# Four graph layers on eight cores: exponents of steps 11 to 13, the first columns of layer 3 and the last sums of layer 1 in another order

### What does this kernel compute?

```python
h = relu(layernorm(x)); x = x + dot_product_attention(h, adj)      # layer 0, one head
h = relu(layernorm(x)); x = x + multi_head_attention(h, adj)       # layer 1, 4 heads of 32, projection and bias
h = relu(layernorm(x)); x = x + gat_with_residual_and_elu(h, adj)  # layer 2
h = relu(layernorm(x)); x = x + gat(h, adj)                        # layer 3

# gat, per layer:
Wh = h @ W                          # layer 2: node weights before, layer norm behind
e = leaky_relu(s1[:, None] + s2[None, :], 0.2)     # s1 = Wh @ a1, s2 = Wh @ a2
alpha = softmax(where(adj > 0, e, -9e15), axis=-1)
out = alpha @ Wh                    # layer 2: out = elu(out + Wh)
```

### What does the change do?

`Z` and `ZM` of steps 11, 12 and 13 of both GAT layers now stand ahead of `AV` of step 7 and the division of the first half. No step's mask is on DVE any more. In layer 2 the first half's `ELU` and layer 3's `LN` and `NR` come some steps later, and `T`, `SC`, `SV`, `SB` and the first two `G` of layer 3, which stood among the last steps of layer 2, come behind its last `AV` and `OUT`. In layer 1 the sums of unit 6 come behind the last low parts, `SV` and `SB` of layer 2 behind the last step, and two `G` move ahead of layer 2's second `LN`. Fifteen matmuls of 128 columns (`FILL`) stand around the maxima row of layer 1's unit 1; they write columns that nobody reads.

```diff
--- before.py
+++ after.py
@@ -58,7 +58,8 @@
 DVE_LOW1 = (21, 22, 24, 25, 26, 28, 29, 30, 31)
 AW = 2 * (DH + 1)
 ACT_ROWS = ((2, 0),)
-DVE_MASK = ((2, 15), (3, 15))
+DVE_MASK = ()
+Z_AHEAD = (11, 12, 13)
 FUSED = (0, 1, 8, 9)
 Z_PLACES, P_PLACES = 12, 8
 S1_ROW0, S1_ROW1 = DK, 3 * DH
@@ -69,7 +70,7 @@
 
 L2_BEFORE = ((4, ("OT", 0)), (5, ("WO", 0)), (6, ("LN", 2, 0)), (8, ("ROOT", 2, 0), ("NR", 2, 0)),
              (9, ("T", 2, 0)), (10, ("V", 2, 0), ("SC", 2, 0)), (11, ("LN2", 0)), (12, ("ROOT2", 0)),
-             (16, ("SV", 2, 0)))
+             )
 
 
 def make_schedule():
@@ -150,7 +151,7 @@
         while waiting and (owed >= 1 or waiting[0][0] == "M"):
             item = waiting.pop(0)
             if item[0] == "M":
-                rows.append(item)
+                rows += [("FILL", 1, 4), item, ("FILL", 1, 11)] if item == ("M", 1, 1) else [item]
             else:
                 put(item)
             owed -= 1 if item[0] == "S1" else 0
@@ -159,20 +160,24 @@
         if s >= LAG and not opens:
             put(("AV", 1, s - LAG))
         put(*rows)
-        if s >= LAG and (s - LAG) % HT == HT - 1:
+        if s >= LAG and (s - LAG) % HT == HT - 1 and s - LAG != steps - HT - 1:
             put(("OUT", 1, (s - LAG) // HT))
+        if s == steps:
+            put(("OUT", 1, 2 * HEADS - 2))
         put(*beside[s])
-    put(("SB", 2, 0), ("WARM", 3), ("OT", 1), ("WARM", 3), *[("G", 2, 0, t, 0) for t in range(HT)], ("WO", 1), ("N2", 0))
+    put(("SV", 2, 0), ("WARM", 4), ("OT", 1), ("SB", 2, 0), ("WARM", 1), *[("G", 2, 0, t, 0) for t in range(HT)], ("WO", 1),
+        ("N2", 0), *[("G", 2, 1, t, 0) for t in range(2)])
 
 
     for layer in (2, 3):
         g = [[[("G", layer, hf, t, kh) for t in range(HT)] for kh in range(2)] for hf in range(2)]
         if layer == 2:
-            put(("LN", 2, 1), ("WARM", 12), ("NR", 2, 1), ("T", 2, 1), ("WARM", 3), *g[1][0][0:2], ("V", 2, 1))
-            put(("SC", 2, 1), ("SA", 2, 0), ("V2", 0), ("LN2", 1), *g[1][0][2:], ("WARM", 12), ("SV", 2, 1), ("SB", 2, 1))
+            put(("LN", 2, 1), ("WARM", 12), ("NR", 2, 1), ("T", 2, 1), ("WARM", 3), ("V", 2, 1), g[1][0][2])
+            put(("SC", 2, 1), ("SA", 2, 0), ("V2", 0), ("LN2", 1), g[1][0][3], ("WARM", 12), ("SV", 2, 1), ("SB", 2, 1))
             put(("WARM", 13), ("N2", 1), *g[0][1], ("V2", 1), ("C", 2, 0), ("CM", 2, 0), ("CB", 2, 0))
         else:
-            put(("ELU", 1), ("LN", 3, 1), ("V", 3, 0), ("WARM", 6), ("NR", 3, 1), ("T", 3, 1), ("WARM", 2), *g[0][0][2:])
+            put(("T", 3, 0), ("WARM", 2), ("SC", 3, 0), ("SV", 3, 0), ("SB", 3, 0), ("ELU", 1), ("LN", 3, 1), ("V", 3, 0),
+                ("WARM", 7), ("NR", 3, 1), ("T", 3, 1), ("WARM", 3), *g[0][0])
             put(*g[1][0][0:2], ("SC", 3, 1), ("SV", 3, 1), ("SB", 3, 1), g[1][0][2], *g[0][1], ("V", 3, 1), ("SA", 3, 0))
             put(("WARM", 1), ("C", 3, 0), ("CM", 3, 0), ("CB", 3, 0), g[1][0][3])
         steps = 2 * T
@@ -181,18 +186,18 @@
         for t in range(HT):
             beside[1 + t] += [("G", layer, 1, t, 1)]
         beside[HT + 1] += [("C", layer, 1)]
-        beside[HT + 2] += [("CM", layer, 8), ("CB", layer, 1)]
-        beside[HT + 3] += [("CM", layer, 9)]
+        beside[HT + 2] += [("CM", layer, T)] * (T in FUSED) + [("CB", layer, 1)]
+        beside[HT + 3] += [("CM", layer, T + 1)] * (T + 1 in FUSED)
         if layer == 2:
-            beside[T + 4] += [("ELU", 0)]
-            beside[T + 5] += [("LN", 3, 0), ("NR", 3, 0)]
-            beside[T + 6] += [("T", 3, 0)]
-            beside[T + 7] += [("SC", 3, 0)]
-            beside[T + 8] += [("SV", 3, 0)]
-            beside[T + 9] += [("SB", 3, 0), ("G", 3, 0, 0, 0), ("G", 3, 0, 1, 0)]
+            beside[T + 7] += [("ELU", 0)]
+            beside[T + 8] += [("LN", 3, 0), ("NR", 3, 0)]
         for s in range(steps + LAG):
             if s < steps:
-                put(*([("ZF", layer, s)] if s in FUSED else [("Z", layer, s), ("ZM", layer, s)]), ("EXP", layer, s))
+                if s not in Z_AHEAD:
+                    put(*([("ZF", layer, s)] if s in FUSED else [("Z", layer, s), ("ZM", layer, s)]))
+                put(("EXP", layer, s))
+            if s == T + LAG - 1:
+                put(*[item for ahead in Z_AHEAD for item in (("Z", layer, ahead), ("ZM", layer, ahead))])
             if s >= LAG:
                 put(("AV", layer, s - LAG))
             if s - LAG in (T - 1, 2 * T - 1):
@@ -807,9 +812,17 @@
                 for _ in range(products):
                     pe.matmul(bank[:, at], ident_b[:], mask_a[:, 0, 0:HALF], start=True, stop=True)
 
+            def keep_busy(unit, products):
+
+                for _ in range(products):
+                    pe.matmul(bank[:, acc1_bank(unit - 1), HALF - P:], ident_b[:], mask_a[:, 0, 0:P], start=False, stop=False,
+                              skip_group_check=True)
+
             for kind, *at in SCHEDULE:
                 if kind == "T":
                     transpose_rows(*at)
+                elif kind == "FILL":
+                    keep_busy(*at)
                 elif kind == "QK":
                     project_qk(*at)
                 elif kind == "V":
@@ -1193,6 +1206,8 @@
                 inverse = bank[:, acc1_bank(u), HT * AW:HT * AW + HT].unsqueeze(2)
                 dve.wait_ge(av_done, nth("AV", 1, u * HT + HT - 1))
                 dve.reciprocal(inverse, sums[:, :, 0, DH:DH + 1]).then_inc(rec1_s, 1)
+                if u == 2 * HEADS - 1:
+                    dve.wait_ge(o_ready, u)
                 dve.tensor_copy(o_sum[:], sums[:, :, 1, 0:DH]).then_inc(rec1_s, 1)
                 dve.wait_ge(rec1_s, 3 * u + 2)
                 dve.tensor_tensor(o_sum[:], sums[:, :, 0, 0:DH], o_sum[:], ALU.add).then_inc(rec1_s, 1)
```

### What does the profiler show before the change?

One profiled execution on the slowest core, in us unless ns is written; L12 is line 12 of the kernel. 1 busy time (PEld: TensorE's weight loads), 2 busy tenths in 40 slices (PEclk: granted clock), 3 DMA queues, 4 the chain that ended last, 5 costly groups with the idle time before them and its releaser, 6 DMA issues. The chain is left out here.

```text
span 233.7 us, 4985 instructions; the slowest of 8 cores (226.6 to 233.7 us)
## 1 busy us (share of the span) xinstructions
PE 201.1 (86%) x1735; PEld 135.5 (58%) x1735; DVE 177.7 (76%) x521; ACT 104.4 (45%) x157; POOL 113.7 (49%) x109
## 2 busy tenths in 40 slices
PE   6878899989997999988899796998897497797893
PEld 6644577675332435454465665574686395686883
DVE  2789972868796549778879999777979808979772
ACT  2274565333344335554556562322565414145741
POOL 4310564242719547868852665076484600207680
PEclk9999999999999569999999997999999758769998
DMA  5998000000212101000000000000000000000011
GB/s 123 265 334 242 9 3 0 3 3 11 53 34 55 51 22 49 6 3 0 4 3 0 0 3 3 0 3 1 0 0 3 0 0 3 3 0 0 1 46 45
DMA packets 8632, 8.08 MB, mean 35 GB/s; under 512 B 2208, under 2 KB 7584, under 8 KB 8608
## 3 DMA queue, kind: packets, MB, share of 16 engines
q1 hardware_dynamic: 8608, 7.76, 11.8%
HBM read 5.65 MB, written 0.52 MB: 26 GB/s over the span
## 5 line engine op out<-in xcount | busy, mean ns | idle before, releaser
L1392 POOL TENSOR_TENSOR p_lo<-p 128x1024 f16<-128x1024 f32 (+1 forms) x34 | 55.0, 1624 | 42.4 <-ACT p L906 42.2
L906 ACT ACTIVATE p<-bank 128x1024 f32<-128x1024 f32 (+1 forms) x48 | 42.2, 882 | 39.6 <-PE bank L639 25.6
L795 PE MATMUL bank<-v,adj_sb 128*128 128x129 f32 x256 | 37.1, 298 | 5.8 <-ACT adj_sb L926 4.8
L795 PEld LDWEIGHTS bank<-v,adj_sb 128*128 128x128 f32 x256 | 33.3, 206 | 8.2 <-issue 4.0
L1428 POOL TENSOR_TENSOR p<-p,mask_t 128x512 f32<-128x512 f32 x22 | 25.8, 1187 | 21.7 <-DVE p L1269 21.7
L1156 DVE CUSTOM_DVE_ANT_0 junk<-bank,mask_a 128x512 bf16<-128x512 f32 x40 | 26.3, 687 | 10.5 <-PE bank L597 8.8
L1156 DVE CUSTOM_DVE_ANT_0 junk<-bank,mask_a,mx_half 128x512 bf16<-128x512 f32 x40 | 28.5, 748 | 6.3 <-PE bank L597 4.9
L926 ACT ACTIVATE adj_sb<-p,s_col 128x512 f32<-128x512 f32 x32 | 22.5, 719 | 22.4 <-POOL p L1428 17.5
L638 PE MATMUL bank<-mask_t,ident_b 128*128 128x512 bf16 x64 | 25.3, 395 | 0.8 <-issue 0.8
L639 PE MATMUL bank<-st_q,st_k 97*128 97x512 f16 x64 | 25.6, 399 | 0.0
L684 PEld LDWEIGHTS bank<-v,p 128*128 128x128 bf16 x256 | 17.0, 100 | 10.3 <-issue 7.9
(11 more groups left out here) (154 smaller groups left out, 383.9 us busy)
## 6 DMA issues: line engine op xcount, KB each, us to landing
adj_sb<-in_adj SPq DMA_DIRECT2D x8, 512.0 KB, 10.5
x_sb<-in_x SPq DMA_DIRECT2D x2, 256.0 KB, 3.9
st_k<-high SPq DMA_DIRECT2D x16, 32.0 KB, 1.9
st_q<-high SPq DMA_DIRECT2D x16, 32.0 KB, 1.9
out<-x_sb SPq DMA_DIRECT2D x4, 128.0 KB, 1.8
w_v<-in_v SPq DMA_DIRECT2D x4, 64.0 KB, 6.5
st_k<-low SPq DMA_DIRECT2D x8, 32.0 KB, 1.9
st_q<-low SPq DMA_DIRECT2D x8, 32.0 KB, 1.9
```

What stands on the lines that cost most here:

```text
L795: last = pe.matmul(bank[:, bk, col:col + VW], p_gat[:, gat_step(layer, s) % P_PLACES, tile_cols(n)], values[:, kt], start=first, stop=(kt ...
L906: act.activation(p32[:, at, 0:width], flat, ACT.Exp, scale=scale).then_inc(exp_done, 1)
L1392: pool.tensor_tensor(p_lo[:, at, cols], p32[:, at, cols], p_hi[:, at, cols], ALU.subtract)\
```

### How fast was the old version?

| | |
|---|---|
| time, median of 3 runs | 235.72 us (235.35 to 236.51) |
| profiled execution, its own time | 235.51 us |
| span of the slowest core (core 5) | 233.7 us, granted clock 0.931 |
| span of the other cores | 226.6 (core 4, clock 0.962) to 231.3 (core 3, clock 0.941) us |
| median span, cores 0 to 3 and 4 to 7 | 228.8 and 228.1 us |
| busy on core 5: PE, DVE, POOL, ACT | 201.1, 177.7, 113.7, 104.4 us |

### Faster or slower?

Run time went down by 3.2%.

| | before | after |
|---|---|---|
| time, median | 235.76 us (235.35 to 236.51, 4 runs) | 228.61 us (227.5 to 231.94, 4 runs) |
| ratio | | 0.9677, 95% interval 0.9617 to 0.9738 |
| profiled execution, its own time | 235.51 us | 227.5 us |
| span of its slowest core | 233.7 us (core 5, clock 0.931) | 225.7 us (core 2, clock 0.977) |
| median span of its eight cores | 228.6 us | 225.1 us |

The change is 7.1 us faster. Two things lie in that: the middle core of the profiled execution ends 3.5 us earlier, and the slowest one is 0.6 us behind it instead of 5.1 us.

A forecast was written before the change was run, and what follows sets the result against it. The kernel goes from engine to engine, so the wait that ends last counts, and the slowest core sets the time. Sum: 235.7 - 3 - 5.8 - 0.3 = 226.6 us, range 222.5 to 231.

The forecast's parts named there:

- Layer 1's clock: Layer 1, core 5: new matmuls fill PE's 0.83 us wait; without the clock drop about 4 us, six chances in ten, counted 3.
- From layer 2 to layer 3: Passage between these layers: exponents ahead feed GpSimd without a gap, DVE waits of 6.4 us fall out; net 5.5 to 6 us.
- ELU's 1.4 us of waiting: Passage from layer 2 to layer 3: 1.4 us of the ELU's 2.23 us was waiting, counted as a gain.
- what came back ahead of layer 3's exponents: Passage from layer 2 to layer 3: about 3 us return, as the columns' chain stands bare behind the last products.
- The end: Layer 3: division starts about 1.2 us later, the 60 matmuls behind it then run without a wait; both cancel.
- Layer 1's end: End of layer 1: a gain of 0 to 0.5 us.

### Why was the prediction right about the time and wrong in two of its parts?

The prediction was 226.6 us, range 222.5 to 231, faster with a chance of 0.90; measured was 228.61 us. The 7.1 us have two main causes. The larger one: layer 3's first columns no longer stand between layer 2's last products, which shortens the passage between the two layers by 5.4 us. The other: fifteen matmuls in layer 1 fill an idle time, and TensorE's clock is no longer seen to halve there; this is worth 3.0 to 3.7 us. In the profiled execution of the kernel before that halving made two cores late, and in 21 of 26 executions one to three of the eight cores were over 3.5 us behind the middle core. A third part of the change, two row maxima ahead of a layer norm, took 2.8 us away again.

**Layer 1's clock.** The prediction was that PE's wait of 0.83 us behind the maxima row of unit 1 lets the granted clock fall to 0.50 on the slowest core, and that filling it wins about 4 us with six chances in ten, counted as 3 us (six tenths of 4 us are 2.4 us, so the sum is 0.6 us too kind there). Measured: 3.0 us with the fill alone put into the kernel before (235.51 to 232.48 us), and 3.7 us lost when it alone is taken out of the changed kernel (232.27 against 228.61 us). In profiled executions with the fill, 40 of 40 cores had a clock of 1.00 from 74 to 84 us; without it 3 of 24 stood between 0.53 and 0.57. The second difference rests on five executions against four whose ranges overlap. A core that keeps its clock gains nothing: the middle core spans 228.9 us in the kernel before with the fill and without it. The wait of 0.83 us is the same on cores that keep the clock and on those that lose it. The Trainium skill, "TensorE: Matmul & The Clock Gate", section "What's actually happening", says that the array is throttled by default and released by activity, and that the watch on that activity does not start with the kernel, so that a change falls at another moment from run to run. The traces agree as far as they go: equal waits, and a drop on two cores of eight in an execution of the kernel before and on none in one of the changed kernel without the fill.

**From layer 2 to layer 3.** The prediction had 6.4 us of DVE waits falling out, with 3 us coming back, and net 5.5 to 6 us. Measured from layer 2's first division to layer 3's first exponents: 32.5 us before, 26.1 us after, less 1.0 us by which the division itself came later, so 5.4 us. The size is nearly right. Its cause was mis-told, and this step failed too: the prediction let the waits fall out because the exponents of three steps come ahead of the division and feed GpSimd without a gap. With all of the change but the exponents ahead, the kernel took 229.07 us, no different from 228.61 us, and the same passage took 26.9 us with no later division, a gain of 5.6 us. What did it is that the chain of layer 3's first half (`LN`, transpose, score columns, spread) left its place among the weighted sums. There PE had waited 1.94 us for the rows to transpose and 1.59 us for the score columns' input, and the sums behind each followed at once; and the clock on core 5 was 0.53 from 184 to 195 us. The masks taken off DVE and the later `ELU` moved in the same run, and none separates them from the chain; PE's wait for the exponents' weights, 1.59 us before, was still 1.60 us there, so it is not what they removed. Exponents ahead alone, without moving that chain, shortened the stretches from layer 2's exponents to the last division by 3.1 us. The two ways remove the same wait, so their gains don't add.

Two smaller terms of that step did not come: ELU's 1.4 us of waiting stayed (2.25 us after, 2.23 us before), and what came back ahead of layer 3's exponents was 3.7 us, not 3 us. Two more row maxima now stand in that stretch, and on five of eight cores the clock was low for longer: 0.80 with 17.3 us, against 0.90 with 16.3 us on the other three.

**The end.** The prediction had layer 3's later division and PE's run without waits cancel. Measured: the division comes 1.0 us later, the last 60 matmuls take 7.0 us instead of 8.5 us, net gain 0.5 us. Nearly right.

**Layer 1's end: the term that failed.** The prediction said "Layer 1's end gives 0 to 0.5 us". The last sums did gain, 0.8 us between the first and the last unit. The passage behind them, from layer 1's last sums to layer 2's first exponents, took 22.1 us instead of 18.0 us (18.0 to 19.3 us by core). Putting only the two row maxima back behind the transpose took the kernel from 228.61 to 225.84 us and the passage to 19.8 us. Half of that is their own time on DVE ahead of the layer norm, 2 x 0.61 us. The other half is the clock: PE ran out of filling matmuls and stood idle for 2.20 us, and the eight matmuls of V then took 1.80 us instead of 1.13 us. Seven of eight cores went that way; the eighth, with the same idle time, kept its clock and passed in 20.9 us. With ten more filling matmuls and the maxima left where they are, V's matmuls took 1.13 us, the passage 21.0 us and the kernel 227.05 us. Of the remaining 1.8 us, the traces give 1.2 us to `SV` and `SB`, which now stand behind layer 1's last sums (0.95 us of vector work, and a wait of 0.57 us in place of one of 0.28 us), and 0.6 us to a third row maximum moved ahead of the second layer norm; no run put these back alone. The prediction gave this passage no term. Yet the diff shows the moves: the row maxima had filled a wait behind the layer norm and went to a place where there was none to fill.

The net of it: 3 for the fill plus 5.8 for the passage plus 0.3 was forecast, 9.1 us; the parts measured 3.0 to 3.7, 5.4, 0.5 and 0.8 us, less 4.1 us, 5.6 to 6.3 us by parts against 7.1 us measured. Taken with the mean of the passage before (18.4 us), it is 0.4 us more. The rest is within what single executions differ by: the changed kernel's own four spread over 4.4 us. That the time fell inside the range is in part luck: the passage cost 4.1 us that no term held, and the range was wide enough for it.

### What carries over to other kernels?

A chain of small steps for the next layer, put between the last products of this one, fills gaps only if each link is ready when its turn comes. Here it was not: PE stood 1.94 us and 1.59 us at two links, the products behind each followed at once, and a clock of 0.53 came on top. When work is moved ahead of a wait, look at what it delays and whether the filler matmuls behind it still reach. On eight cores read every core: a halving of the clock on one core of eight does not show on the middle core (228.9 us with and without the fill) and sets the time (235.5 against 232.5 us).

### What did the runs show of the hardware?

The clock fell behind short idle times, and not each time. In layer 1 PE had waits of 0.35 us and 0.83 us within 2.5 us on all 24 cores profiled without the fill; the clock fell behind them on 3 and stayed up on 21. With the fill, which leaves the wait of 0.35 us, it stayed up on 40 of 40. Core 0 of the kernel before with only the exponents of steps 11 to 13 moved ahead:

```profile
core 0: us, PE busy (x) PEld busy (x) DVE busy (x) ACT busy (x) POOL busy (x), PEclk, DMA share, GB/s
74.00:84.00 10.00, 9.19 (x49) 3.31 (x50) 3.56 (x12) 2.84 (x4) 6.46 (x4) 0.56 0.18 45
```

PE is busy for 9.19 us of 10 and does 49 matmuls, where the other cores of this execution, which kept the clock, have 78 to 96 on record in the same stretch. On core 5 of the kernel before the clock was 0.50 from 76 to 85 us, and PE was busy all that time. In the passage to layer 2 an idle time of 2.20 us was followed by a lower clock on 16 of 24 cores (0.61 from 147 to 151 us on one) and by a full one on 8; 1.10 us at the same place left it at full on all eight cores. The Trainium skill, "TensorE: Matmul & The Clock Gate", section "Why this matters for your kernels", advises against idle gaps between bursts of matmuls, and means longer ones than these. The direction agrees here, and the measured idle times of 0.83 us and 2.20 us were enough on some cores. With ten more matmuls that compute nothing in that idle time the passage took 21.0 us instead of 22.1 us.
